# Column tiles for the first layer's product, an earlier exp, and half sums on GpSimd in a two-layer attention tower

### Which function is being tuned?

```python
# 512 samples, 40 fields, K = 32 channels, two layers of 200 outputs
for wq, wk, wv, cw in params:
    x0_wk = inputs * wk                                    # b f k
    x0_wv = inputs * wv
    xi_wq = res * wq                                       # b g k (g = 40, then 200)
    phi = jnp.einsum('bfk,bgk->bkfg', x0_wk, xi_wq)
    alpha = jax.nn.softmax(phi, axis=2)                    # over the 40 fields f
    x = alpha * jnp.transpose(x0_wv, (0, 2, 1))[:, :, :, None]
    out = jnp.einsum('bkc,cj->bjk', x.reshape(Bb, Kk, -1), cw[0])
    outs.append(out); res = out
z = jnp.concatenate(outs, axis=1).sum(axis=-1)
# then three dense layers: 416 -> 512 -> 256 -> 1
```

### Which lines change?

- The first layer's product is formed in four column tiles of 32 samples-by-channels each, in place of one full-width matmul per chunk.
- ScalarE takes layer 0's exp before the exp of round 0, in place of after it.
- VectorE sums layer 0's exp after the first normalizing product, in place of after the second.
- GpSimd adds rounds 2 and 3 over the first 200 columns (h = 0) into the first half of `pair`, once TensorE has read the pair of rounds 0 and 1; TensorE's sums of rounds 2 and 3 cover h = 1 alone, and `half_of` sums the new half at the start of the next turn.

```diff
+            def add_half(t, u):
+                pool.wait_ge(s["exp_made"], t * 5 + 4)
+                pool.wait_ge(s["pair_read"], t + 1)
+                pool.tensor_tensor(pair[:, :, 0:G], ex[:, u, :, 2, 0:G], ex[:, u, :, 3, 0:G], ALU.add
+                                   ).then_inc(s["half_made"], 1)
...
                 if live(t + 3):
                     scale_x0(t + 3, 1 - u)
+                if live(t):
+                    add_half(t, u)
...
                     norm(t - 1, 1 - u, 0)
-                    norm(t - 1, 1 - u, 1)
                 if live(t + 3):
                     sum_0(t + 3, 1 - u)
                     rec_0(t + 3)
+                if live(t - 1):
+                    norm(t - 1, 1 - u, 1)
...
+                if live(t + 3) and not filling:
+                    exp_0(t + 3, 1 - u)
                 for r in range(Q):
                     if live(t):
                         exp_1(t, u, r)
-                    if r == 0 and live(t + 3) and not filling:
-                        exp_0(t + 3, 1 - u)
...
-                for h in range(KH):
+                for h in range(1 if r in (2, 3) else 0, KH):
                     for b in range(NB):
                         src = pair[:, b, h * G:(h + 1) * G] if r == 1 else ex[:, u, b, r, h * G:(h + 1) * G]
                         ins = pe.matmul(pS[K * b:K * b + K, :], sel[:, h, :], src,
-                                        start=(r == 2 and h == 0), stop=(r == Q - 1 and h == KH - 1),
-                                        skip_group_check=True)
-                if r == Q - 1:
-                    ins.then_inc(s["sums_made"], 1)
+                                        start=(r == 2), stop=False, skip_group_check=True)
+                if r == 1:
+                    ins.then_inc(s["pair_read"], 1)
+
+            def half_of(t):
+                pe.wait_ge(s["half_made"], t + 1)
+                for b in range(NB):
+                    ins = pe.matmul(pS[K * b:K * b + K, :], sel[:, 0, :], pair[:, b, 0:G], start=False, stop=True,
+                                    skip_group_check=True)
+                ins.then_inc(s["sums_made"], 1)
...
                 for ch in GROUPS[g]:
                     n = min(ROWS0, C0 - ch * ROWS0)
-                    ins = pe.matmul(pO[:, 0:G], x0T[0:n, ch, :], cw0_sb[0:n, ch, :],
-                                    start=(ch == 0), stop=(ch == NCH - 1))
+                    for b in range(NB):
+                        cols = slice(K * b, K * b + K)
+                        ins = pe.matmul(pO[cols, 0:G], x0T[0:n, ch, cols], cw0_sb[0:n, ch, :],
+                                        start=(ch == 0), stop=(ch == NCH - 1), skip_group_check=True)
...
                     sums_of(t - 1, 1 - u, Q - 1)
+                    half_of(t - 1)
```

More of the change, by code:

```diff
@@ L184, in cin_tower @@
             x0_turned x0T_kept out0_made out0_kept z0_made z0_kept c_made c_stored u_loaded xphi_made
-            phi_made exp_made pair_made sums_made rec_made rec_spread rec_stored rec_copied mult_made x_summed xsum_kept spilled
+            phi_made exp_made pair_made pair_read half_made sums_made rec_made rec_spread rec_stored rec_copied mult_made x_summed xsum_kept spilled
             step_loaded step_turned step_kept step_made z1_added early_loaded last_rows dense_moved
```

### What does the profiler show before the change?

The page is one execution under the profiler, slowest core; times in us unless marked ns, Lnnn a source line. Parts: engine busy times, 40 slices in busy tenths (PEclk is TensorE's granted clock), DMA queues, the critical chain, the costliest instruction groups (busy, mean ns, idle before and its releaser), DMA issues.

```text
span 2737.3 us, 103244 instructions
## 1 busy us (share of the span) xinstructions
PE 2573.4 (94%) x42248; PEld 2053.0 (75%) x42248; DVE 2189.8 (80%) x2178; ACT 1678.2 (61%) x2240; POOL 2041.7 (75%) x1220
## 2 busy tenths in 40 slices
PE   0659999999999999999999999999999999999989
PEld 0547777777777878878888888778788888888866
DVE  1458888878888888888888888878888888888852
ACT  1436666666666666666666666666666666666641
POOL 6757888867778888877778888877777777777730
PEclk9889999999999999999999999999999999999989
DMA  3142222222222222232222222223222222222243
GB/s 94 29 129 53 58 54 58 54 72 55 57 63 72 73 70 76 69 87 73 70 72 73 72 73 72 68 63 96 69 73 69 74 66 75 66 76 66 76 119 93
DMA packets 204747, 196.78 MB, mean 72 GB/s; under 512 B 52746, under 2 KB 201706, under 8 KB 204667
## 3 DMA queue, kind: packets, MB, share of 16 engines
q1 hardware_dynamic: 197114, 186.38, 25.3%
q0 software_dynamic: 7168, 9.03, 1.8%
q10 hardware_dynamic: 384, 0.26, 0.1%
HBM read 141.22 MB, written 61.77 MB: 74 GB/s over the span
## 4 chain that ended last, share of the span: by engine, by line
PE 89%; POOL 3%; DVE 2%; DMA 2%; issue 1%; SPq 1%; ACT 1%; ACTq 0%; DVEq 0%; POOLq 0%
PE pO L898 21%; PE pF L873 19%; PE pSX L854 13%; PE pSX L921 13%; PE pF L825 7%; PE pR L909 4%; PE pSX L926 3%; PE pO L886 3%; PE pO L815 2%; DVE rec L524 2%; POOL ex L371 1%; PE pF L838 1%; PE pO L1061 1%; POOL x L416 1%; POOL x L413 1%
## 5 line engine op out<-in xcount | busy, mean ns | idle before, releaser
L685 ACT ACTIVATE ex<-pF 128x1600 f32<-128x1600 f32 x640 | 965.4, 1508 | 704.5 <-PE pF L873 704.5
L539 DVE TENSOR_TENSOR ex<-ex,pR 128x2000 f32<-128x2000 f32 x512 | 1121.5, 2231 | 115.1 <-PE pR L909 86.5
L408 POOL TENSOR_TENSOR pair<-ex 128x1600 f32<-128x1600 f32 x128 | 459.9, 3593 | 306.9 <-ACT ex L685 306.9
L873 PE MATMUL pF<-xphi,wphi 32*128 32x200 f32 x10240 | 617.3, 355 | 36.3 <-ACT ex L685 35.3
L898 PE MATMUL pO<-cw_sb,x0T 124*128 124x200 f32 (+1 forms) x3328 | 635.0, 342 | 1.3 <-ACT x0T L672 1.3
L898 PEld LDWEIGHTS pO<-cw_sb,x0T 124*128 124x128 f32 (+1 forms) x3328 | 556.6, 191 | 62.4 <-issue 60.3
L873 PEld LDWEIGHTS pF<-xphi,wphi 32*128 32x128 f32 x10240 | 418.9, 185 | 176.2 <-issue 102.0
L423 POOL TENSOR_TENSOR x<-abc 128x1600 f32<-128x1600 f32 x128 | 368.6, 2880 | 173.9 <-PE pF L825 173.8
L416 POOL TENSOR_TENSOR x<-x,abc 128x1600 f32<-128x1600 f32 x128 | 464.2, 3626 | 10.0
L921 PE MATMUL pSX<-ex,vsel 128*32 128x200 f32 x8192 | 447.7, 337 | 0.0
L524 DVE RECIPROCAL rec<-pSX 128x200 f32<-128x200 f32 x128 | 180.2, 1408 | 244.8 <-PE pSX L854 244.8
(11 more groups left out here) (102 smaller groups left out, 2346.6 us busy)
## 6 DMA issues: line engine op xcount, KB each, us to landing
rec_bc<-r_rows SPq DMA_DIRECT2D x254, 200.0 KB
c_rows<-c SPq DMA_DIRECT2D x256, 100.0 KB
u<-c_rows SPq DMA_DIRECT2D x128, 200.0 KB, 2.4
cwq<-cw_b SPq DMA_DIRECT2D x96, 195.3 KB
x_scratch<-xsum SPq DMA_DIRECT2D x126, 125.0 KB, 3.5
xq<-x_scratch SPq DMA_DIRECT2D x96, 125.0 KB
r_rows<-rec SPq DMA_DIRECT2D x127, 50.0 KB, 1.9
e_rows<-ekf SPq DMA_DIRECT2D x8, 640.0 KB, 3.9
```

The source lines that it names most:

```text
L408: pool.tensor_tensor(pair[:], ex[:, u, :, 0, :], ex[:, u, :, 1, :], ALU.add).then_inc(s["pair_made"], 1)
L539: dve.tensor_tensor(ex[:, u, b, :, :], ex[:, u, b, :, :], pR[:, b % 2, 0:KH * G].unsqueeze(1).to_broadcast([P, Q, KH * G]), ALU.mult).then ...
L685: nc.scalar.activation(ex[:, u, :, r, :], pF[:, :, 0:KH * G], ACT.Exp).then_inc(s["exp_made"], 1)
L873: ins = pe.matmul(pF[:, b, h * G:(h + 1) * G], wphi[K * b:K * b + K, u, n:n + P], xphi[K * b:K * b + K, u, h * G:(h + 1) * G], start=True, ...
```

### How long did it take before?

| | |
|---|---|
| time, median of three runs | 2735.87 us |
| the profiled execution: time, span | 2739.15 us, 2737.3 us |
| busy share: TensorE, VectorE, ScalarE, GpSimd | 94%, 80%, 61%, 75% |
| turn near 1400 us (start of the z0 matmuls to the next) | 19.60 us |
| exp of a round of layer 1 (L685, 128x1600) | 1.51 us |
| exp of layer 0 (L725, 128x1600) | 1.53 us |
| GpSimd: pair sum (L408), scalings (L413, L416) | 3.59, 2.88, 3.63 us |
| first layer's product (L898) | 3328 matmuls, 635.0 us busy |
| sums over ex (L854) | 6144 matmuls, 339.7 us busy |

### What was expected?

TensorE (19.6 us a turn) and a ScalarE-GpSimd chain were taken as both critical; 0.5 - 0.34 = about 0.2 us a turn x 128 = 26 us gave about 2710, predicted as 2706 us, range 2674 to 2724.

### What happened to the run time?

Change in run time: +2.7%.

The changed kernel takes 2810.52 us (median of four runs, 2803.55 to 2817.42), the kernel before 2736.14 us beside it: ratio 1.0271, 95% interval 1.0245 to 1.0297. It is slower by 74 us, outside the range of the prediction and on the other side of no change. The profiled execution has a span of 2815.6 us, with a mean granted clock of 0.965 (0.986 before).

What follows compares the result with a forecast made beforehand.

Steps and rivals of the forecast that it cites:

- A chain over ScalarE and GpSimd is as critical as TensorE: Round 1's product through exp, pair sum and two scalings to the transposes: it and TensorE arrive there at the same moment.
- The early exp of the first layer frees 0.5 us: On ScalarE: the first layer's exp, moved into idle time ahead of round 0, lets round 1's exp start 0.5 us earlier.
- The half sum's own matmuls: On TensorE between transposes and round 1: they add 0.34 us outside the chain's stretch, leaving about 0.2 us gained a turn.
- The column tiles save TensorE about 0.2 us a turn: First layer's product on TensorE: four tiles side by side take 0.17 us against 0.19 us full-width, over 26 matmuls a turn.
- The strongest way to slower: Row-fetching turns: GpSimd's added 1.8 us delays pair sum and transposes, 60 turns x 0.6 us, about 2750 us; slower 0.07.

### Why was the prediction wrong?

The main cause: the column tiles make TensorE's program longer, and two of its seven loops then no longer fit in what the engine keeps of it. One f32 matmul is four instructions, so the tiles add 39 matmuls or 156 instructions to a turn; a two-turn pass grows by 312, less 32 that the fewer sums take off, from 1328 or 1359 to 1608 or 1639. By this count the two loops lie on eight of the 16 KB blocks in which code is loaded, and the other five on seven. In the loops over turns 2 to 21 and 86 to 97 the code is read again at 14 branches (192 code packets in place of 55), and each time TensorE stands for 2.9 to 4.4 us, for 0.9 to 3.2 us more amid the transposes, and has 0.50 of its clock for 7 to 10 us. With the same work and empty instructions that shift the loops, those two loops took 115.9 us less (416.7 and 233.4 us for 492.4 and 273.6) and the code packets fell to 67. With the column tiles alone put into the kernel before, it took 2784.1 us (one run) and read 157 packets; with the whole change but the tiles it took 2697.9 us and read 54. The Trainium skill, page "Runtime: NRT & Kernel Launch", section "Instruction fetch mechanics", says that TensorE holds 128 KiB or 2048 instructions, refilled in 16 KiB blocks, and that a taken branch whose target lies outside the current window has to wait until that code is fetched. The packets of 16 KB and the gaps at the branches agree with that. The same section puts that window at only two blocks; the runs speak against it for TensorE, since bodies of 1296 to 1671 instructions on six or seven blocks looped without a reload.

Step by step:

- A chain over ScalarE and GpSimd is as critical as TensorE: right. With the tiles (19.36 us) and without them (19.35 us) a turn is equally long once the chain is the longer of the two; the transposes begin 0.13 us after the scalings end. TensorE waits about 0.13 us a turn for GpSimd there, where 0.3 us was forecast.
- The early exp of the first layer frees 0.5 us: right, 0.48 us (exp of round 1 starts 1.03 us behind its product, 1.51 us before).
- The half sum's own matmuls take 0.34 us of that back, so a turn gains 0.2 us: right in kind and a little small. From the transposes to the product of round 1 an even turn takes 6.45 us in place of 6.09, 0.36 us more; from there to the next transposes 12.93 in place of 13.59, of which the early exp is 0.48 us and the rest lies in shorter waits around GpSimd's three operations. A steady turn gained 0.30 us, and over the five loops without a reload it was 0.28 us.
- The column tiles save TensorE about 0.2 us a turn, with no cost beside it: this is the step that failed. Their blocks are 0.11 us a turn shorter on TensorE; put alone into the kernel before they shortened a steady turn by 0.08 us, and with the rest of the change by nothing. Their cost, a fourfold count of instructions in a loop of which the engine keeps a limited length, had no term in the sum. That term is 14 reloads of 8.3 us, 116 us against a forecast gain of 30. The two loops were timed in the profiled execution of 2817.4 us, so without the term it would be at 2817.4 - 115.9 = about 2702 us, inside the predicted range of 2674 to 2724 us; this is an estimate and no run.
- The strongest way to slower is a GpSimd too full in the turns that fetch rows: it did not happen. Of the three loops that fetch rows two became shorter (391.2 us for 397.0, 393.7 for 398.4), and the third was too (416.7 for 421.7) when empty instructions moved it. The half sum (1.90 us) fits in GpSimd's idle time; a delay of this kind shows in one turn, which took 21.8 us for 21.0, with TensorE waiting 2.47 us for GpSimd in place of 1.22.

What stays open is why, with all loops moved by 50 instructions, 5 of 18 passes on eight blocks went without a reload, and why a reload costs 5.6 to 8.4 us in different loops. Part of it is the second gap of 0.9 to 3.2 us amid the transposes, which comes at all 14 reloads of the changed kernel and at none in the kernel with all loops moved by 50 instructions and the one with the tiles alone.

### What carries over to other kernels?

Splitting a matmul into tiles that run side by side took TensorE no longer here (2.51 us for 2.56), but it multiplies the instructions. Ahead of it, count the instructions of the loop body, with an f32 matmul as four and a transpose as two, and look at the code packets in the profile. A gap on "issue" at the first instruction of each pass, with more code packets than the program is long, is a reload, and it may hit one loop and spare its twin, since it depends on where the loop starts. When a change has several parts, the one that only relieves an engine which isn't alone on the critical path is the first to leave out: here the kernel without the column tiles took 2697.9 us, 1.4% under the kernel before, and with them 2810.5 us.

### What did the runs show of the hardware?

- TensorE kept loop bodies of 1296 to 1671 instructions on six or seven 16 KB blocks without reading them again, and read nine packets again in a pass for bodies of 1608 to 1671 instructions on eight blocks (in most passes, 13 of 18, of the kernel with its loops moved by 50 instructions). The counts fit in all six kernels: 55 before, 66 + 126 after, 67 with the loops moved to fit, 66 + 117 with all loops moved by 50 instructions, 54 at full width, 67 + 90 with the tiles alone. Which loops touch eight blocks depends on how many instructions lie ahead of the counted program; this one number isn't measured but fitted, and 58 to 60 of them place the stalls in the right loops of all six.
- Ninety instructions on TensorE with two satisfied semaphore waits each took 9.7 us, 0.11 us apiece, more than a matmul instruction of a column tile (0.68 us for sixteen, 0.04 us each), so they are no free filler.
- After an idle time of 3.90 us at a branch the granted clock stood at 0.50 from 308 to 316 us, where the kernel before had 1.00 from 303 to 316 us; the block of sixteen matmul instructions took 1.56 us in place of 0.86, which is part of what a reload costs.
